# Rotation sums, norms and a key split moved between slots in two attention layers

### Which function is being tuned?

```python
def _rope(x, cos, sin):
    x1, x2 = jnp.split(x, 2, axis=-1)
    rot = jnp.concatenate([-x2, x1], axis=-1)
    return x * cos[None, :, None, :] + rot * sin[None, :, None, :]
...
qkv = jnp.einsum('bsh,oh->bso', hidden_states, w_qkv) + b_qkv   # 32 heads of q, 8 of k and v, 16 wide
q = _rope(q, cos, sin)
k = _rope(k, cos, sin)
k = jnp.repeat(k, Q_PER_KV, axis=2)       # 4 in l0a; l3a has 32 heads of k and v
v = jnp.repeat(v, Q_PER_KV, axis=2)
scores = jnp.einsum('bqhd,bkhd->bhqk', q, k) * SM_SCALE
scores = jnp.where(mask[None, None], scores, jnp.finfo(scores.dtype).min)
probs = jax.nn.softmax(scores, axis=-1)
ctx = jnp.einsum('bhqk,bkhd->bqhd', probs, v).reshape(B, S, HIDDEN)
out = jnp.einsum('bsh,oh->bso', ctx, w_dense) + b_dense
```

### What was edited?

The last sum of a rotation is taken out of `rotate` and issued by VectorE in the next slot, behind that slot's maxima, in both layers with rotation. In `l0a` alone the norms of the next batch are computed at the end of slots 4 and 6 (before: 3 and 4) and turned in slots 5 and 7 (before: 4 and 5); the second half of the repeated keys is split by ScalarE at the end of slot 2 (before: in slot 3, behind the second half of the queries), and the two low parts swap their slots; the weights are turned in slots 18, 32, 49 and 66 (before: 18, 29, 42 and 55).

```diff
--- before.py
+++ after.py
@@ -116,7 +116,7 @@
 
 FIRST_SLOT, LAG, LAST_SLOT = -6, 6, 78
 CLOADS = 160
-WEIGHT_SLOTS = {18: 0, 29: 1, 42: 2, 55: 3}
+WEIGHT_SLOTS = {18: 0, 32: 1, 49: 2, 66: 3}
 
 
 def extras(c, slot):
@@ -133,10 +133,10 @@
         1: turns(1, 1),
         2: part("q1"),
         3: [("x", b - 1, 2)] + part("k1"),
-        4: [("m", b, 0)] + part("v0") + [("n", b, 0)],
-        5: part("v1") + [("n", b, 1)],
+        4: [("m", b, 0)] + part("v0") + [("n", b, 0)] * c["full"],
+        5: part("v1") + [("n", b, int(c["full"]))],
         6: turns(2, 0),
-        7: [("x", b - 1, 3)] + turns(2, 1),
+        7: [("x", b - 1, 3)] + turns(2, 1) + [("n", b, 1)] * (not c["full"]),
         8: [("m", b, 1)] + turns(3, 0),
         9: [("o", b - 1, 0)] + turns(3, 1),
         10: [("o", b - 1, 1)] + part("q0", 1),
@@ -1050,8 +1050,6 @@
                         heads_of(b, 0, 1, None)
                         return
                     heads_of(b, int(part[1]), int(part[0] == "k"), bank)
-                    if part == "q1" and not c["full"]:
-                        heads_of(b, 1, 1, None)
 
                 def work(what, b, k):
                     bank = work_bank(c, what, b, k)
@@ -1090,6 +1088,8 @@
                     for what, b, k in extras(c, slot):
                         if not turns_first(what, k):
                             work(what, b, k)
+                    if not c["full"] and slot % 16 == 2 and 0 <= slot < 64:
+                        heads_of(slot // 16, 1, 1, None)
 
             def l1a(l):
                 E.to(l, 0, "pre")
@@ -1384,6 +1384,8 @@
                     i = b % 3
                     E.to(l, b)
                     E.need("lnT", t)
+                    if not c["full"]:
+                        E.need("qe", 3)
                     E.sig(dve.tensor_scalar(V.ln, x[:, 2 * ((b + 1) % BATCH) + t, :], amv[:, i, t, 0:1], anw[:, 1, i, t:t + 1],
                                             ALU.subtract, ALU.mult), "xn")
 
@@ -1395,13 +1397,19 @@
                     dve.tensor_tensor(dst, src, cos.broadcast_to([P, TT, nh, HD]), ALU.mult)
                     dve.tensor_tensor(tv[:, :, :, 0:8], src[:, :, :, 8:16], sin[:, :, :, 0:8].broadcast_to([P, TT, nh, 8]), ALU.mult)
                     E.link(dve.tensor_tensor(tv[:, :, :, 8:16], src[:, :, :, 0:8], sin[:, :, :, 8:16].broadcast_to([P, TT, nh, 8]), ALU.mult))
-                    E.sig(dve.tensor_tensor(dst, dst, tv, ALU.add), "qe")
+
+                def rotated_sum(b, k):
+
+                    part = c["parts"][k]
+                    dst = V.qf if part[0] == "q" else V.kf
+                    E.to(l, b)
+                    E.sig(dve.tensor_tensor(dst, dst, V.tmp[:, :, 0:dst.shape[2], :], ALU.add), "qe")
 
                 def rests(b, n):
 
                     hh, k = divmod(n, 2)
                     E.to(l, b)
-                    E.need("sd" if c["rope"] is None else "sh", n + 1)
+                    E.need("sd" if c["rope"] is None else "sh", n + 1 if c["full"] or n < 2 else 6 - n)
                     part = c["parts"].index(("k" if k else "q") + str(hh)) if c["rope"] is None else None
                     src = source(V, c, hh, k, None if part is None else work_bank(c, "p", b, part))
                     for a_ in range(2) if k and not c["full"] else [None]:
@@ -1462,11 +1470,15 @@
                         E.sig(dve.tensor_tensor(x[:, 2 * b + k, :], PS[:, bank, :], x[:, 2 * b + k, :], ALU.add), "res")
 
                 gathers = {-4: 1, -3: 2, -2: 3, 45: 0}
-                late = {12: (1, 0), 13: (1, 1), 4: (0, 2), 5: (0, 3)}
+                late = {12: (1, 0), 13: (1, 1), 4: (0, 2), 5: (0, 3)} if c["full"] else {12: (1, 0), 13: (1, 1), 4: (0, 3), 5: (0, 2)}
+                norms = (3, 4) if c["full"] else (4, 6)
                 for slot in range(FIRST_SLOT, LAST_SLOT):
                     b, i = divmod(slot, 16)
                     if 0 <= slot < 64:
                         maxima(slot)
+                    for what, nb, k in extras(c, slot - 1):
+                        if what == "p" and c["rope"] is not None and c["parts"][k][0] != "v":
+                            rotated_sum(nb, k)
                     if c["rope"] is not None and i in late and 0 <= b + late[i][0] < BATCH:
                         rests(b + late[i][0], late[i][1])
                     for w in extras(c, slot):
@@ -1475,8 +1487,8 @@
                         gather(gathers[slot])
                     if -1 <= slot < 3 or 46 <= slot < 50:
                         roots(3 if slot < 3 else 1, (slot + 1) % 47 % 4)
-                    if 3 <= i < 5 and 0 <= b < BATCH:
-                        norm(b, i - 3)
+                    if i in norms and 0 <= b < BATCH:
+                        norm(b, norms.index(i))
 
             def l1a(l):
                 moments(l, 2)
```

### What did one profiled run look like?

One profiled execution on the slowest core, in us unless ns is written; L12 is line 12 of the kernel. 1 busy time (PEld: TensorE's weight loads), 2 busy tenths in 40 slices (PEclk: granted clock), 3 DMA queues, 4 the chain that ended last, 5 costly groups with the idle time before them and its releaser, 6 DMA issues.

```text
span 2127.0 us, 37541 instructions
## 1 busy us (share of the span) xinstructions
PE 1933.9 (91%) x14840; PEld 1539.7 (72%) x14840; DVE 1279.1 (60%) x2554; ACT 1038.4 (49%) x1847; POOL 727.9 (34%) x1038
## 2 busy tenths in 40 slices
PE   3778998799999999999999999878899979899997
PEld 3656765678888888788888887657677747777765
DVE  4676674465666666666666655554666624676753
ACT  2424443454656655665566555633455534254542
POOL 4899992552223222322223225256000225100001
PEclk9877996897999999999999999989999979899998
DMA  2100000111112121212121211112000111000001
GB/s 94 40 6 2 2 3 2 47 35 28 41 51 60 51 60 50 60 50 60 50 60 50 60 50 48 23 40 70 1 2 2 32 31 45 6 3 2 3 2 40
DMA packets 45678, 72.47 MB, mean 34 GB/s; under 512 B 4769, under 2 KB 14113, under 8 KB 45505
## 3 DMA queue, kind: packets, MB, share of 16 engines
q1 hardware_dynamic: 35248, 52.05, 8.3%
q10 hardware_dynamic: 9776, 17.44, 3.1%
q0 software_dynamic: 480, 0.60, 0.1%
HBM read 67.44 MB, written 2.23 MB: 33 GB/s over the span
## 4 chain that ended last, share of the span: by engine, by line
PE 73%; POOL 14%; DVE 4%; issue 3%; ACT 2%; DMA 2%; SPq 0%; POOLq 0%; DVEq 0%; ACTq 0%
PE PS L1671 48%; POOL dq L822 6%; PE PS L2023 4%; POOL dq L823 4%; PE PS L1902 3%; PE PS L1790 3%; PE PS L1958 2%; PE PS L1864 2%; PE PS L1846 2%; PE PS L1687 1%; PE PS L2034 1%; PE PS L2037 1%; PE PS L2035 1%; PE PS L1884 1%; ACT fa L1018 1%
## 5 line engine op out<-in xcount | busy, mean ns | idle before, releaser
L1671 PE MATMUL PS<-wC,xT 128*128 128x256 f32 (+2 forms) x1776 | 302.7, 325 | 7.8 <-DVE xT L1449 4.5
L1018 ACT ACTIVATE fa<-PS 128x384 f32<-128x384 f32 (+1 forms) x384 | 181.5, 526 | 231.3 <-PE PS L1867 229.8
L1671 PEld LDWEIGHTS PS<-wC,xT 128*128 128x128 f32 x1776 | 258.1, 198 | 33.8 <-issue 10.1
L1353 DVE TENSOR_REDUCE small<-PS 128x3 f32<-128x384 f32 (+1 forms) x384 | 213.1, 597 | 78.2 <-PE PS L1846 76.5
L653 POOL CAST wC<-stage 128x512 fp32r<-128x512 f32 x97 | 63.0, 650 | 407.7 <-PE PS L1671 230.8
L1671 PE MATMUL PS<-wC 128*128 128x512 f32 x768 | 192.6, 407 | 10.1 <-POOL wC L861 10.1
L1671 PEld LDWEIGHTS PS<-wC 128*128 128x128 f32 x768 | 146.3, 192 | 57.9 <-issue 20.8
L861 POOL TENSOR_TENSOR wC<-fa,wC 128x512 fp32r<-128x512 f32 x64 | 85.3, 1355 | 300.3 <-ACT wC L1136 300.2
L1671 PE MATMUL PS<-xT,wC 128*128 128x256 f32 x1152 | 151.6, 291 | 2.9 <-issue 2.9
L1671 PEld LDWEIGHTS PS<-xT,wC 128*128 128x128 f32 x1152 | 143.7, 195 | 10.3 <-issue 10.3
L1671 PE MATMUL PS<-rt,wC 128*128 128x256 f32 x1152 | 149.7, 288 | 0.0
(11 more groups left out here) (269 smaller groups left out, 3828.8 us busy)
## 6 DMA issues: line engine op xcount, KB each, us to landing
fa<-scratch_G ACTq DMA_DIRECT2D x66, 256.0 KB, 4.3
stage<-in_w_l1a_q SPq DMA_DIRECT2D x32, 256.0 KB, 3.2
stage<-in_w_l1a_g SPq DMA_DIRECT2D x32, 256.0 KB, 3.1
stage<-in_w_l1a_o SPq DMA_DIRECT2D x32, 256.0 KB, 2.9
stage<-in_w_l1a_kv SPq DMA_DIRECT2D x17, 256.0 KB, 3.2
stage<-in_w_l2a SPq DMA_DIRECT2D x12, 256.0 KB, 2.8
stage<-in_w_l3a SPq DMA_DIRECT2D x12, 256.0 KB, 2.8
x<-in_x SPq DMA_DIRECT2D x4, 512.0 KB, 10.4
```

The costliest lines, as they stand in the source:

```text
L1018: E.sig(act.activation(V.pt[:, 2 * (i % 2) + j, 0:cols], PS[:, j, 0:cols], ACT.Exp, scale=c["scale"]), "pt")
L1353: E.sig(dve.tensor_reduce(nm[:, o_ % 2, 0:n, h:h + 1].rearrange("p t h -> p (t h)"), PS[:, 2 + j, 0:384 if c["causal"] else 512].rearrange ...
L1671: ins = pe.matmul(dst, a, b_, start=(i == 0), stop=(i == len(terms) - 1), skip_group_check=True)
```

### How fast was the old version?

| what | value |
|---|---|
| time, median of 3 runs (range) | 2128.09 us (2125.82 to 2129.11) |
| the profiled execution's own time | 2128.74 us |
| its span in the trace | 2127.0 us |
| mean granted TensorE clock | 0.934 |
| busy share: TensorE, VectorE, ScalarE, GpSimd | 91%, 60%, 49%, 34% |
| chain that ended last: TensorE, GpSimd, VectorE | 73%, 14%, 4% |

### What was expected?

In the first softmax layer VectorE, not arithmetic, was taken to hold up TensorE around slots 2 to 5 of each batch. 2128 us less 9 (waits) and less 10 (clock) gives about 2110 us, range 2095 to 2122 us.

### What happened to the run time?

The kernel now needs 0.53% less time.

The changed kernel takes 2116.89 us (median of 9 runs, 2113.19 to 2126.73), the kernel before, timed beside it, 2130.14 us (median of 9, 2125.82 to 2134.63). The ratio is 0.9947, with a 95% interval from 0.9928 to 0.9966: 11.3 us less (0.0053 x 2130.14), between 7.2 and 15.3.

A forecast was written before the change was run, and what follows sets the result against it.

The forecast's parts named there:

- the sum of independent waits: First softmax layer, 150 to 332 us: two thirds of TensorE's 14.3 us of named waits should go, about 9 us.
- TensorE's 14.3 us of waits: First softmax layer, 150 to 332 us: waits for maxima, normalised rows and dequantised weights, most of which should go.
- the wait for weights: First softmax layer: TensorE waited 3.3 us, once, for dequantised weights; asking eleven slots later, GpSimd has long finished.
- The maxima overtaking the sum: First softmax layer, around slots 2 to 5: maxima run ahead of the rotation's sum (1.27 us), cutting TensorE's 7.2 us wait.
- strongest way to the other side: Both layers, every rotation: later sum delays ScalarE's split and stacked turns over 1 us, TensorE idles; about 2134 us; slower: 0.05.
- The clock's 10 us: First softmax layer: one low-clock stretch per batch, about half recovered, some 10 us over four batches; least certain term.
- the two stretches: Two 20 us stretches with idle spots followed by granted clocks 0.74 and 0.69, worth 5.2 and 6.2 us of full clock.
- The last softmax layer: TensorE busy 49.84 of 50 us at clock 1.00; the moved sum brings under 1 us, counted as nothing.

### Why was the prediction right, and where its sum was wrong?

The prediction said faster, 2110 us, within 2095 to 2122; the kernel takes 2116.89. Side and range held, the gain was forecast at 18 us and measured at 11.3 us (7.2 to 15.3).

**The main cause of the gain is the later turning of the weights.** In the first softmax layer GpSimd dequantises four blocks back to back and is done between 329 and 332 us in all traces in which its work is the same, whatever the other engines do. The old slot 55 wanted the last block at that very time, so it was a floor: TensorE could not pass it before GpSimd was done. The third block, turned in the old slot 42, left only 3.8 us of room. These numbers show the cause. With the weights back in their old slots and all else as changed, the ratio to before was 1.0007: nothing left of the gain (a wait of 2.8 us for a PSUM bank that the late sum frees took part in that). With only the weight slots moved it was 0.9965, 7.5 us less (4.3 to 10.9). And with the norms and the split moved, the weights in their old slots and the sum as before, the ratio was 0.9996, and the wait for GpSimd grew from 3.3 to 6.0 us; the same kernel with the later weight slots had 0.9943, and when GpSimd instead handed the weights over early, in the old slots and leaving out half of the codes, the ratio fell to 0.9923. GpSimd's share of the chain that ended last is 14% in the three traces with the old slots and the full load, and 3 or 4% in four traces with later slots or early weights.

**The step that failed is the sum of independent waits.** The prediction took TensorE's 14.3 us of waits (7.2 for maxima, 3.8 for norms, 3.3 for weights), counted two thirds of them, 9 us, and gave the wait for weights no other rank than the rest. But what was saved ahead of slot 55 was worth nothing as long as the floor stood, and lifting the floor alone was worth more than its 3.3 us (7.5 us, 4.3 to 10.9). TensorE's idle time between slots 0 and 63 of the layer fell from 25.2 to 19.0 us in the profiled executions, 6.2 us where 9 were counted. The profile before had the hint: GpSimd held 14% of the chain that ended last, and 3.3 us of wait at the end of a chain that GpSimd fills is the distance to the floor, not the price of it.

**The maxima overtaking the sum** was counted as a gain and is none: with the sum at once in both layers the ratio was 0.9943 (0.9926 to 0.9961), with it late 0.9947 (0.9928 to 0.9966). TensorE's waits for maxima fell from 7.2 to 1.6 us, those for ScalarE's exponentials rose from 0.7 to 8.1 us. ScalarE walks its list in order; it stands at the split that needs the late sum, and the next exponentials stand behind it. The prediction had this mechanism as its strongest way to the other side, at the stacked turns rather than the exponentials and with a loss of 6 us; it only cancelled.

**The clock's 10 us**, called the least certain term, did not come in the two stretches for which it was worked out: 0.74 and 0.66 after, 0.74 and 0.69 before, in the profiled executions. But the changed kernel's was the longest of nine. Over whole runs the median granted clock rose from 0.936 (twenty runs) to 0.940 (nine runs); 0.004 of 2117 us is some 8 us of full clock, an estimate from rounded values, and near the size that was forecast. Between slots 0 and 63 of the first softmax layer the profiled executions lost 39 us of full clock before and 36 us after, 21 us with the sum at once, 31 us with the weight slots moved alone. Which part of the change brings the clock back is not shown: single executions differ by as much.

**The last softmax layer** was counted as nothing. For the later sum there that held, as far as the intervals tell: with the sum late only in the first layer the ratio was 0.9946. But in the traces part of the lead over the kernel before was lost from this layer's start to the end of the kernel: of 10.6 us in the changed kernel 2.0 us were left, of 19.4 us with the sum at once 15.0, of 12.5 us with the weight slots moved alone 10.3. Why is open; the sum had no term for it.

That the time lies inside the range is therefore in part luck: the waits gave less than was counted, the term for the clock came out near its size for no shown reason, and a loss in the last layer was left out.

**What stays open:** how much the moved norms and split add once the floor is lifted. The ratios with them (0.9943, 0.9926 to 0.9961) and without them (0.9965, 0.9949 to 0.9980) overlap. Nor is it shown which of the three later slots does how much, and why the floor was worth more than the wait at it; a floor also swallows whatever lead an execution gains from its clock, which fits, but was only argued.

### What carries over to other kernels?

Where another engine works through a fixed load in the background, look up when it is done and when its result is first wanted: if the two coincide, that spot is a floor, whatever is saved ahead of it becomes waiting, and the order of business is to want the result later or to have it sooner. The Trainium skill (Perfetto Trace Analysis, Optimization Strategy) says to find the gaps on the engine that bounds and what they wait for; this case agrees that the gap names the culprit (3.3 us, GpSimd), but its length was not its worth (7.5 us alone, and the whole gain in company). And an operation that is moved behind another on one engine moves every consumer that waits for it, and all that stands behind that consumer in its own engine's order: read those waits before counting the gain.

### What did the runs show of the hardware?

The clock can fall at a spot that another execution passes at full clock. In the last softmax layer TensorE went through a wait of 0.68 us at slot 14 of the first batch at a granted clock of 1.00 in the kernel before, and fell to its lower level of 1.2 GHz behind the very same wait with the sum at once there (0.70 over 10 us, 0.50 from 1874 to 1880 us). Between slots 13 and 16 of that batch this cost 2.8 to 4.0 us in the four traces with the sum at once there and the norms moved in the first layer, and nothing in the kernel with the weight slots moved alone, though all have the same order of work in this layer.

One profiled execution can miss a gain of this size: the changed kernel's took 2126.73 us, against a median of 2116.89 over nine runs. With the norms moved alone and the floor in place, 12 runs lay between 2126.2 and 2129.8 us. That the floor swallows the clock's scatter ahead of it would fit, but the kernel before, with the same floor, ranged from 2122.1 to 2136.1 us in the 17 runs timed beside them, so it is not shown.

The rotation's sum over 128x512 elements, both inputs in SBUF, took 0.692 to 1.635 us beside a busy GpSimd in the first softmax layer of the kernel before, and 0.691 to 0.693 us in the last one, where GpSimd is idle. The Trainium skill (SBUF — State Buffer, Who interferes with whom) says that a VectorE instruction with two inputs in SBUF contends with GpSimd's reads for a shared port, and that the order of issue decides which of the two waits. The trace agrees that the sum takes longer beside GpSimd, by up to 0.94 us; which of the two came first at each sum no run here shows.
